# Expert tiles of a mixture-of-experts layer started from three tile tables, with the last row writes put between the results

### Which function is being tuned?

```python
logits = xf @ gate_W + gate_b
weights = jax.nn.softmax(logits, axis=-1)
top_w, top_i = jax.lax.top_k(weights, TOP_K)            # 2 of 8 experts
comb = jnp.sum(top_w[..., None] * jax.nn.one_hot(top_i, E), axis=1)
def body(acc, params):
    W1e, b1e, W2e, b2e, we = params
    h = jax.nn.gelu(xf @ W1e + b1e, approximate=False)  # 128 -> 512
    y = h @ W2e + b2e                                   # 512 -> 128
    return (acc + we[:, None] * y, None)
```

### Which lines change?

In the layers with no capacity limit and no shared experts (0 and 2), `before_all` is true. The table is then worked out in three parts: tiles 0 to 7 from the counts after two groups, 8 to 15 after three, and the rest after four; the first two hold only tiles that their expert has already filled. Two more small matmuls give the counts. The rows of groups three and four are counted on semaphores of their own. The first eight loads wait for `routed` (given by the last table) and the rows of groups one and two; the next eight for those of group three; the rest for those of group four. GpSimd no longer writes group four's 16 blocks of rows in one go: it writes two of them behind the two result writes of each of the first eight tiles.

```diff
+    TABLES = ((0, TURN, 2), (TURN, 2 * TURN, 3), (2 * TURN, TILES + AHEAD, GROUPS)) if before_all \
+        else ((0, TILES + AHEAD, GROUPS),)
...
+    WRITES = ["scattered", "scattered", "scattered_g2", "scattered_g3"] if before_all else ["scattered"] * GROUPS
...
                 sp.wait_ge(s["routed"], 1)
-                sp.wait_ge(s["scattered"], had["scattered"] + 2 * J * 16)
+                sp.wait_ge(s["scattered"], core.pool_count["scattered"])
                 for v in range(TURN):
                     load(0, v)
-                with sp.Fori(1, n_turns) as k:
+                if before_all:
+                    sp.wait_ge(s["scattered_g2"], core.pool_count["scattered_g2"])
+                    for v in range(TURN):
+                        sp.wait_ge(stored[v], ST * 16 + had[f"stored{v}"])
+                        load(1, v)
+                    sp.wait_ge(s["scattered_g3"], core.pool_count["scattered_g3"])
+                with sp.Fori(2 if before_all else 1, n_turns) as k:
...
                     pe.wait_ge(s["masked"], g + 1)
+                    if before_all and g in (1, 2):
+                        pe.matmul(part_totals[g], core.ones[:, :], upto_j[:, :, GJ], start=True, stop=True)
...
+                def table(n):
+
+                    lo, hi, _ = TABLES[n]
+                    whole, tiles, n_i = n == len(TABLES) - 1, slice(lo, hi), hi - lo
+                    if whole:
+                        dve.wait_ge(s["totals"], 1)
+                        chain(dve.tensor_scalar(count[:, :], totals_ps, float(capacity or T), None, ALU.min))
+                    else:
+                        chain(dve.tensor_scalar(count[:, :], part_totals[n + 1], float(1 - SLOTS), None, ALU.add))
+                    chain(dve.tensor_tensor(full[:, :, :], over(count[:, :], 2, 16), over(core.tile_starts[:, :], 1, E), ALU.is_gt))
+                    chain(dve.tensor_reduce(n_of[:, :], full[:, :, :], AX.X, ALU.add))
+                    if n:
+                        chain(dve.tensor_tensor(n_of[:, :], n_of[:, :], done[:, 0:E], ALU.subtract))
...
+                    if whole:
+                        dve.tensor_copy(tile_i[:, tiles], tile_e[:, tiles]).then_inc(s["routed"], 1)
+                        dve.wait_ge(s["routed"], 1)
+                    else:
+                        chain(dve.tensor_copy(tile_i[:, tiles], tile_e[:, tiles]))
+                        chain(dve.tensor_tensor(fresh[:, :], n_of[:, :], upto[:, :], ALU.subtract))
+                        chain(dve.tensor_scalar(fresh[:, :], fresh[:, :], float(hi), 0.0, ALU.add, ALU.max))
+                        chain(dve.tensor_tensor(fresh[:, :], fresh[:, :], n_of[:, :], ALU.min))
+                        chain(dve.tensor_tensor(done[:, 0:E], done[:, 0:E], fresh[:, :], ALU.add))
...
                     place(g)
                     if shared is not None:
                         add_shared(2 * g + 1)
+                    if before_all and g in (1, 2):
+                        table(g - 1)
...
+                for g in range(3 if before_all else GROUPS):
                     pool.wait_ge(s["placed"], g + 1)
                     pool.wait_ge(s["rows"], g + 1)
                     for k in range(2):
...
+                        write_rows(g, k, range(GJ))
+                if before_all:
+                    pool.wait_ge(s["placed"], GROUPS)
+                    pool.wait_ge(s["rows"], GROUPS)
+                    for v in range(TURN):
+                        pool.wait_ge(s["y_read"], v + 3)
+                        write_results(v)
+                        for k in range(2):
+                            write_rows(3, k, (v,))
+                with pool.Fori(1 if before_all else 0, n_turns) as k:
                     for v in range(TURN):
                         wait_turn(pool, s["y_read"], k * TURN + v + 3, core.passed)
...
+                        write_results(v)
```

More of the change, by code:

```diff
@@ L1100, in experts @@
     had = dict(core.pool_count)
-    core.pool_count["scattered"] += 2 * J * 16
+    before_all = shared is None and capacity is None
+    TABLES = ((0, TURN, 2), (TURN, 2 * TURN, 3), (2 * TURN, TILES + AHEAD, GROUPS)) if before_all \
+        else ((0, TILES + AHEAD, GROUPS),)
+    for lo, hi, after in TABLES[:-1]:
+        assert after * GJ * P * 2 > (hi - 1) * SLOTS + E * (SLOTS - 1)
+    WRITES = ["scattered", "scattered", "scattered_g2", "scattered_g3"] if before_all else ["scattered"] * GROUPS
+    for name in WRITES:
+        core.pool_count[name] += 2 * GJ * 16
     for v in range(TURN):
@@ L1130, in experts @@
         full = buf("full", [P, E, 16])
+        done, fresh = buf("done", [P, E + 1]), buf("fresh", [P, E])
         past, jump = buf("past", [P, TILES + AHEAD, E]), buf("jump", [P, TILES + AHEAD, E])
@@ L1178, in experts @@
         totals_ps = core.ps[:, totals_at:totals_at + E]
+        part_totals = [None, *(core.ps[:, at:at + E] for at in
+                               ((5 if one_set else 6 + g % 2) * BANK + BANK // 2 for g in (1, 2)))]
         EARLY = 2 * GROUPS
@@ L1677, in place @@
                         chain(dve.tensor_copy(seen[:, :, 0], upto_j[:, :, GJ]))
-                dve.wait_ge(s["made"], 3)
+                dve.wait_ge(s["made"], 4 if before_all else 3)
                 chain(dve.tensor_scalar(region[:, :, :], core.expert_m8[:, :, :], float(T), float(E * T - 1), ALU.mult, ALU.add))
@@ L1732, in add_products @@
                     dve.sem_inc(s["prod_added"], 1)
+                def table(n):
[10 more added lines that the diff above has]
+                        chain(dve.tensor_tensor(n_of[:, :], n_of[:, :], done[:, 0:E], ALU.subtract))
+                    chain(dve.tensor_tensor_scan(upto[:, :], keep[:, 0, 1:E + 1], n_of[:, :], float(lo), ALU.mult, ALU.add))
+                    chain(dve.tensor_scalar(skip[:, :], n_of[:, :], -1.0, float(REGION), ALU.mult, ALU.add))
+                    if n:
+                        chain(dve.tensor_tensor(fresh[:, :], done[:, 1:E + 1], done[:, 0:E], ALU.subtract))
+                        chain(dve.tensor_tensor(skip[:, :], skip[:, :], fresh[:, :], ALU.add))
+                    chain(dve.tensor_tensor(past[:, tiles, :], over(core.tile_no[:, tiles], 2, E), over(upto[:, :], 1, n_i),
+                                            ALU.is_ge))
+                    chain(dve.tensor_tensor(jump[:, tiles, :], past[:, tiles, :], over(skip[:, :], 1, n_i), ALU.mult))
+                    chain(dve.tensor_reduce(block_e[:, tiles], jump[:, tiles, :], AX.X, ALU.add))
+                    chain(dve.tensor_tensor(block_e[:, tiles], block_e[:, tiles], core.tile_no[:, tiles], ALU.add))
+                    if n:
+                        chain(dve.tensor_scalar(block_e[:, tiles], block_e[:, tiles], done[:, 0:1], float(-lo), ALU.add, ALU.add))
+                    chain(dve.tensor_scalar(block_e[:, tiles], block_e[:, tiles], float(E * REGION), None, ALU.min))
+                    chain(dve.tensor_copy(block_i[:, tiles], block_e[:, tiles]))
+                    chain(dve.tensor_reduce(tile_e[:, tiles], past[:, tiles, 0:E - 1], AX.X, ALU.add))
+                    if whole:
[7 more added lines that the diff above has]
+                        chain(dve.tensor_tensor(done[:, 0:E], done[:, 0:E], fresh[:, :], ALU.add))
@@ L1818, in _ @@
                         route(g)
[L1821 to L1836, removed]
+                table(len(TABLES) - 1)
                 if score == "logit":
@@ L1892, in _ @@
                 pool.memset(keep[:, :, 0:1], 0.0).then_inc(s["made"], 1)
+                if before_all:
+                    pool.memset(done[:, :], 0.0).then_inc(s["made"], 1)
                 for k in range(2):
@@ L1895, in _, with write_rows, write_results @@
                               base=own + k * T, channel_multiplier=1).then_inc(s["made"], 1)
-                pool.wait_ge(s["made"], 5)
+                pool.wait_ge(s["made"], 6 if before_all else 5)
                 pool.wait_ge(core.filled, 16 * FILLS)
-                for g in range(GROUPS):
+                def write_rows(g, k, js):
+                    for j in js:
+                        pool.indirect_dma_start(core.slots, bass.IndirectOffsetOnAxis(ap=idx[:, k, g * GJ + j:g * GJ + j + 1], axis=0),
+                                                row[k][:, g * GJ + j, :], None, bounds_check=ROWS - 1, oob_is_err=False)\
+                            .then_inc(s[WRITES[g]], 16)
+                def write_results(v):
+                    for t in range(ST):
+                        pool.indirect_dma_start(core.results,
+                                                bass.IndirectOffsetOnAxis(ap=xbuf[v][:, t, C:C + 1].bitcast(I32), axis=0),
+                                                ybuf[v][:, t, :], None, bounds_check=own + 2 * T - 1, oob_is_err=False)\
+                            .then_inc(stored[v], 16)
+                for g in range(3 if before_all else GROUPS):
                     pool.wait_ge(s["placed"], g + 1)
@@ L2069, in metaformer @@
```

(2 more changed lines are left out.)

### What does the profiler show before the change?

One profiled execution on the slowest core, in us unless ns is written; L12 is line 12 of the kernel. 1 busy time (PEld: TensorE's weight loads), 2 busy tenths in 40 slices (PEclk: granted clock), 3 DMA queues, 4 the chain that ended last, 5 costly groups with the idle time before them and its releaser, 6 DMA issues. The chain is left out here.

```text
span 2075.8 us, 33937 instructions
## 1 busy us (share of the span) xinstructions
PE 1376.4 (66%) x8936; PEld 1000.6 (48%) x8937; DVE 1242.3 (60%) x2735; ACT 783.1 (38%) x1795; POOL 947.8 (46%) x795
## 2 busy tenths in 40 slices
PE   4489750999077266666665528936399646999993
PEld 2369640899033011111112517825299614899993
DVE  4479870233776899999997752357233386422334
ACT  2189620444053544444443323323033214554441
POOL 1010047455010399999994474507555400743551
PEclk7589855999586576666566558955599867999996
DMA  3700111221301253544443002151122302111224
GB/s 141 313 2 1 52 72 50 70 66 53 81 10 18 52 104 105 104 105 104 105 102 125 31 21 61 57 162 49 57 68 67 90 22 115 50 54 35 67 67 122
DMA packets 131465, 157.23 MB, mean 76 GB/s; under 512 B 19658, under 2 KB 96047, under 8 KB 130784
## 3 DMA queue, kind: packets, MB, share of 16 engines
q1 hardware_dynamic: 113968, 125.57, 22.2%
q0 software_dynamic: 17408, 30.60, 4.5%
HBM read 101.30 MB, written 59.64 MB: 78 GB/s over the span
## 5 line engine op out<-in xcount | busy, mean ns | idle before, releaser
L1911 POOL DMA_INDIRECT results<-ex_y,ex_x x288 | 291.9, 1014 | 322.9 <-DVE ex_y L1873 204.7
L1904 POOL DMA_INDIRECT slots<-ex_row,ex_idx x256 | 254.5, 994 | 233.4 <-DVE ex_idx L1675 130.6
L853 PE MATMUL ps<-xn_cm,ident 64*64 64x512 f32 x1024 | 213.6, 919 | 112.4 <-POOL xn_cm L976 112.3
L1589 ACT ACTIVATE ex_hid<-ps,ex_w_all 128x256 f32<-128x256 f32 x416 | 174.3, 471 | 291.4 <-PE ps L1435 290.5
L1446 PEld LDWEIGHTS ps<-ex_w_all,ex_hid 128*128 128x128 f32 x2304 | 278.5, 192 | 6.5
L1446 PE MATMUL ps<-ex_w_all,ex_hid 128*128 x2304 | 280.5, 275 | 0.0
L1435 PE MATMUL ps<-ex_xT,ex_w 128*128 128x256 f32 x1152 | 277.6, 385 | 0.7 <-DVE ex_xT L1859 0.7
L889 ACT ACTIVATE ps<-ss_dt_room,ss_a 128x510 f32 (+1 forms) x256 | 166.1, 681 | 235.9 <-DVE xn_cm L927 138.9
L1435 PEld LDWEIGHTS ps<-ex_xT,ex_w 128*128 128x128 f32 x1152 | 211.4, 194 | 24.6 <-DVE ex_xT L1859 1.0
L976 POOL TENSOR_TENSOR xn_cm<-xn_cm,xn_tm 128x1024 f32<-128x1024 f32 x64 | 150.6, 2353 | 129.5 <-DVE xn_cm L927 129.5
L1873 DVE TENSOR_TENSOR ex_y<-ps,ex_w_all 128x256 f32<-128x256 f32 x104 | 44.2, 425 | 190.1 <-PE ps L1446 189.9
(11 more groups left out here) (377 smaller groups left out, 2215.2 us busy)
## 6 DMA issues: line engine op xcount, KB each, us to landing
xn_tm<-bc SPq DMA_DIRECT2D x128, 256.0 KB, 4.3
ex_x<-slots SPq DMA_DIRECT2D x152, 129.0 KB, 2.2
slots<-fill SPq DMA_DIRECT2D x18, 924.5 KB, 14.3
ex_row<-results SPq DMA_DIRECT2D x32, 512.0 KB, 7.2
ex_w_all<-in_L_experts SPq DMA_DIRECT2D x24, 578.0 KB, 8.1
scan_b<-bc SPq DMA_DIRECT2D x32, 256.0 KB, 3.7
results<-ex_y,ex_x POOLq DMA_INDIRECT x288, 2.3
results<-fill SPq DMA_DIRECT2D x4, 1024.0 KB, 26.2
```

What stands on the lines that cost most here:

```text
L853: last = pe.matmul(y_ps[h][o:o + Q, :], core.ident[r:r + Q, r:r + Q], rows[r:r + Q, h, :], start=False, stop=stop)
L1589: act.activation(hid[u % 2][:, f, :], h_ps[u % 2][:, f, :], act_fn, bias=of(e, B1 + f, B1 + f + 1) if bias else 0.0).then_inc(s["act"], 1)
L1904: pool.indirect_dma_start(core.slots, bass.IndirectOffsetOnAxis(ap=idx[:, k, j:j + 1], axis=0), row[k][:, j, :], None, bounds_check=ROWS - ...
L1911: pool.indirect_dma_start(core.results, bass.IndirectOffsetOnAxis(ap=xbuf[v][:, t, C:C + 1].bitcast(I32), axis=0), ybuf[v][:, t, :], None, ...
```

### How fast was the old version?

| | |
|---|---|
| median time | 2081.13 us (2081.07 to 2081.15) |
| profiled execution: its own time / its span | 2077.54 / 2075.8 us |
| busy, TensorE / VectorE / ScalarE / GpSimd | 66% / 60% / 38% / 46% |
| GpSimd, writes of rows to slots (L1904) | 256 x 994 ns |
| GpSimd, writes of results (L1911) | 288 x 1014 ns |
| SyncE, loads of a tile from slots | 152 x, 129 KB, 2.2 us to landing |

### What did the forecast say?

GpSimd's row writes were taken to bound the kernel where the change acts, with VectorE late in layer 2: 2081.1 - 35 (layer 0) - 16.5 (layer 2), about 2030 us, with 2023 to 2042 us for 8 times in 10.

### Faster or slower?

Change in run time: -2.2%.

The changed kernel took 2034.64 us, median of four runs, against 2081.10 us of four runs of the kernel before: ratio 0.9779, 95% interval 0.9762 to 0.9796, or 46 us less. The profiled execution took 2036.68 us and its span is 2034.9 us, 40.9 us shorter than the span before.

A forecast was written before the change was run, and what follows sets the result against it.

The forecast's parts named there:

- Layer 0 starts 40 us earlier: Layer 0: first tile loads start 40 us earlier, at about 322, after the 32nd row write and VectorE's table.
- Layer 0 gives back 5 us: Layer 0, first tiles: GpSimd's four writes per tile, 5.15 us, set the pace; the stall sums to 5 us.
- The first result comes as long behind the load as before: Layer 0: the first result write comes 12.5 us behind the first load, and what follows stays the same.
- Layer 2: the table comes 8 us later, and everything hangs on it: Layer 2: VectorE's table ends at 1470, first result write at 1483 in place of 1500.60; gain 16.5 us.
- TensorE falls to its lower clock in the stalls, about 2140 us: Rival, both tile loops: twice 3.73 us per tile for some 15 tiles each, 110 us lost; slower: chance 0.03.

### Why was the prediction right, and which terms were off?

The main cause is the start of TensorE's tiles. Before, TensorE stood still until GpSimd had written all 64 blocks of rows, 1.29 us each. The change lets it start as soon as 32 of them have landed and VectorE's tile table is there; the table came last, by 1.4 us in layer 0 and by 23.6 us in layer 2. With the first loads held back until all 64 had landed, the last 16 row writes again in one go and the added tables left in, the kernel took 2082.38 us against 2082.79 us before (interval 0.9988 to 1.001): the early start is the whole gain, to within some 2.5 us. The forecast was 2030 us within 2023 to 2042; measured were 2034.64 us.

- *Layer 0 starts 40 us earlier.* Right in size: the loads went from 84.8 to 44.9 us behind the first row write, 39.9 us. One step behind it missed. The prediction put two added tables at 8.5 us, hid 4 us of them in waits of VectorE, and had the table ready at about 322 us, together with the row writes. The table came 6.3 us later than before and not 4.5. Before it ended at 315.4 us, so 4.5 us would have given 319.9; with 6.3 it ended at 321.7 on the old time scale. That the forecast 322 came out is two slips that cancel, which is luck. The loads then waited for the table 1.4 us beyond the row writes.
- *Layer 0 gives back 5 us.* Right: GpSimd needs 5.14 us for the four writes of each tile in the first turn of eight tiles, TensorE waited for the loads of tiles 14, 15 and 16 at that pace, and the turn from tile 8 to 16 took 35.0 instead of 29.86 us, 5.2 us. With group four's row writes left out, the stall was 0.
- *The first result comes as long behind the load as before.* Too small by 1.7 us in layer 0: 11.2 us before, 12.9 after. The loads now share the DMA engines with GpSimd's row writes and landed in a median of 2.7 us instead of 2.2; the first up matmul (of an expert's first product) came 0.8 us later behind the load. The other 0.9 us are TensorE's longer work at the lower clock level behind that, and why the clock rose later is open. Layer 0 gained 33.1 us, forecast 35.
- *Layer 2: the table comes 8 us later, and everything hangs on it.* Right: 8.4 us later. But the first result was counted 12.5 us behind the load, layer 0's distance; layer 2's own was 13.1 us before (1487.52 to 1500.60) and 13.6 after. No row writes ran beside these loads, and they landed in 2.2 us before and after, so the 0.5 us have another cause, which is open. The load went 0.8 us behind the table where it was counted at once, and the stall was 1.7 us and not 1 (it is gone with group four's row writes left out). So 13.7 us instead of 16.5.
- *TensorE falls to its lower clock in the stalls, about 2140 us.* It did not happen: TensorE waited three times in layer 0 and once in layer 2, never over 1.6 us, and the clock was granted in full through the stalled turns of both layers. The mechanism exists at another size. With the last 16 row writes in one go TensorE waited 13.7 us once, the granted clock around the end of the wait was 0.53, and the turn lost 16.5 us.

The main mechanism was right. The small terms erred to the hopeful side: 1.7 us for the first result in layer 0, and in layer 2 0.4 for the table, 0.8 for the load behind it, 1.1 for the first result and 0.7 for the stall. Together that is 4.7 us (35 + 16.5 against 33.1 + 13.7).

### What carries over to other kernels?

When one engine's long queue holds back a loop on another, ask what the first items need, and let only that be waited for. Two partial tables of 4 to 5 us each on VectorE put the start off by 1.4 us in layer 0, where GpSimd's row writes were nearly as late, and by all of 8.4 us in layer 2, where VectorE decided the start. Work that is postponed comes back in the queue of the engine that does it: laid between results it lost 5.2 us in layer 0, in one go 16.5 us. In layer 2, where GpSimd stood idle before the first result, one go had no stall where interleaving lost 1.7 us, but its row writes ran beside the first loads and the first result came 1.2 us later; the two orders came out within 0.4 us. What the order is worth depends on who is late.

### What did the runs show of the hardware?

- A stall cost more than the waits in it: three waits of up to 1.6 us, 3.8 together, left the granted clock at 1.00 and cost 5.2 us; one of 13.7 us was followed by a clock of 0.53 (mean over the 9 us around its end) and cost 16.5 us. Eight up matmuls took 3.62 us behind that wait and 1.89 at the full clock.
- GpSimd's indirect writes of 128 rows come 1.29 us apart, whether they go to slots or results and whether TensorE runs or not, and show as 0.98 us busy. They landed in a median of 2.3 to 2.4 us (2.8 to 3.0 beside tile loads), so the busy time is not the time of the transfer. The Trainium skill, Perfetto Trace Analysis, "DMA Instruction — SWDGE (GPSIMD)", says that the profiler's end is when the last descriptor has been generated and not when the data has moved; this trace agrees in that 0.98 us are counted where about 2.4 pass to landing.
- Two streams of small transfers slow each other: with 11 or 12 indirect writes beside them, the first eight loads of 129 KB landed in a median of 2.7 to 2.8 us in five stretches of four kernels, and in 2.2 to 2.3 in seven stretches without. In layer 2 the order of the row writes alone made it 2.8 instead of 2.2. The writes took 2.8 to 3.0 us beside the loads and 2.3 to 2.4 alone.
